# Middle attention: each tile's weighted sums issued one tile later, its maxima and exponentials one tile earlier

## The diff under test

On PE a tile's weighted sums are issued behind the next tile's transposes instead of behind its own, and the last tile's come after the loop. On ACT the next tile's exponentials come ahead of this tile's copy instead of behind it. On DVE the next tile's maxima come ahead of this tile's sums and copy, and a tile's `finish` comes behind the next tile's copy. The instructions, their operands, the buffers and the semaphores that they wait for are the same.

```diff
--- before.py
+++ after.py
@@ -688,6 +688,14 @@
                             t = mm([[SA, SB_], [QK2[:, 0, :], VPS]][i % 2][n][:, :], GQT[:, i * P:(i + 1) * P], GKT[:, n * 512:(n + 1) * 512], start=True, stop=True)
                         t.then_inc(g_s, 1)
 
+                    def weighted(i):
+                        pe.wait_ge(g_ptc, q * (2 * TPS) + 2 * i + 2)
+                        if i:
+                            pe.wait_ge(g_out, G + i)
+                        for k in range(TPS):
+                            t = mm(OUTP[:, 0:P], GPT[:, i % 2, k * P:(k + 1) * P], GV[:, k, :], start=(k == 0), stop=(k == TPS - 1))
+                        t.then_inc(g_av, 1)
+
                     scores(0)
                     for i in range(TPS):
                         if i + 1 < TPS:
@@ -700,12 +708,9 @@
                         for k in range(TPS):
                             t = tr([TPS_, PTB][k // 4][:, (k % 4) * P:(k % 4 + 1) * P], GP[:, i % 2, k * P:(k + 1) * P], IDF[:, :])
                         t.then_inc(g_pt, 1)
-                        pe.wait_ge(g_ptc, q * (2 * TPS) + 2 * i + 2)
                         if i:
-                            pe.wait_ge(g_out, G + i)
-                        for k in range(TPS):
-                            t = mm(OUTP[:, 0:P], GPT[:, i % 2, k * P:(k + 1) * P], GV[:, k, :], start=(k == 0), stop=(k == TPS - 1))
-                        t.then_inc(g_av, 1)
+                            weighted(i - 1)
+                    weighted(TPS - 1)
                     pe.wait_ge(g_out, G + TPS)
 
             pe.wait_ge(mask_ready, 2)
@@ -817,7 +822,7 @@
                     for n, bank in enumerate((QK2[:, 0, :], VPS)):
                         A(GQT[:, n * 512:(n + 1) * 512], bank[:, :], ACT.Copy).then_inc(g_projc, 1)
                     A(GV[:, 0:4, :], OUTP[:, :].rearrange("p (a b) -> p a b", a=4), ACT.Copy).then_inc(g_projc, 1)
-                    for i in range(TPS):
+                    def exponentials(i):
                         act.wait_ge(g_max, G + i + 1)
                         if i >= 2:
                             act.wait_ge(g_pt, G + i - 1)
@@ -826,6 +831,11 @@
                         for n in range(2):
                             e = A(GP[:, i % 2, n * 512:(n + 1) * 512], banks[n][:, :], ACT.Exp, bias=GMX[:, i % 2, 2:3], accum_out=GSUM[:, i % 2, n:n + 1])
                         e.then_inc(g_exp, 1)
+
+                    exponentials(0)
+                    for i in range(TPS):
+                        if i + 1 < TPS:
+                            exponentials(i + 1)
                         act.wait_ge(g_pt, G + i + 1)
                         if i >= 2:
                             act.wait_ge(g_av, G + i - 1)
@@ -1054,6 +1064,8 @@
 
                     row_max(0)
                     for i in range(TPS):
+                        if i + 1 < TPS:
+                            row_max(i + 1)
                         dve.wait_ge(g_exp, G + i + 1)
                         dve.tensor_tensor(GSUM[:, i % 2, 2:3], GSUM[:, i % 2, 0:1], GSUM[:, i % 2, 1:2], ALU.add).then_inc(g_tot, 1)
                         dve.wait_ge(g_tot, G + i + 1)
@@ -1064,9 +1076,9 @@
                         if i >= 2:
                             dve.wait_ge(g_av, G + i - 1)
                         dve.tensor_copy(GPT[:, i % 2, 512:1024], PTB[:, :]).then_inc(g_ptc, 1)
-                        if i + 1 < TPS:
-                            row_max(i + 1)
-                        finish(i)
+                        if i:
+                            finish(i - 1)
+                    finish(TPS - 1)
 
             outer_statistics(1)
             enter()
```

## The program it belongs to

```python
x = x + 0.5 * ffn_ref(layernorm(x))          # six layers, local attention in 16 heads
x = x + attn_ref(layernorm(x))               # the middle attention
x = x + 0.5 * ffn_ref(layernorm(x))          # the same six layers

def attn_ref(x):                             # x is (2, 1024, 128)
    q = einsum('bne,de->bnd', x, Wq)
    k = einsum('bne,de->bnd', x, Wk)
    v = einsum('bne,de->bnd', x, Wv)
    logits = einsum('bnd,bmd->bnm', q, k)    # 1024 x 1024 for each sequence
    score = softmax(logits, axis=-1) / sqrt(128)
    return einsum('bnm,bmv->bnv', score, v)
```

## Baseline

| | before |
|---|---|
| median of 3 runs | 3731.04 us (3729.94 to 3732.82) |
| the profiled execution: its own time | 3728.12 us |
| its span, mean granted clock | 3726.3 us, 0.984 |
| busy: PE, DVE, ACT, POOL | 3440.7 us (92%), 2920.8 us (78%), 2782.3 us (75%), 2371.4 us (64%) |
| first sequence's eight tiles, first scores to last `finish` | 1824.26 to 1872.25 us |
| second `finish` after the first, in both sequences | 5.43 us |

### Its profile

How to read it: one execution, slowest core, us unless ns; L and a number is a source line. 1 busy time by engine, 2 the same in 40 slices (tenths; PEclk the granted TensorE clock), 3 DMA queues, 4 the chain that set the end, 5 groups by cost and what they waited for, 6 DMA issues and landing times.

```text
span 3726.3 us, 175219 instructions
## 1 busy us (share of the span) xinstructions
PE 3440.7 (92%) x72227; PEld 2589.2 (69%) x72227; DVE 2920.8 (78%) x8497; ACT 2782.3 (75%) x10046; POOL 2371.4 (64%) x3082
## 2 busy tenths in 40 slices
PE   5999999999999999999768999999999999999997
PEld 4777776777777777776446777777777776777775
DVE  6887887887887888886457887887887887887884
ACT  3887887887887787787226887787887887887884
POOL 6775775675675676675006766766766765775662
PEclk9999999999999999999788999999999999999998
DMA  3001001000100100100001001001001001000000
GB/s 85 16 13 26 20 10 31 19 12 20 30 10 20 27 14 21 27 13 9 3 6 38 11 17 30 13 16 28 17 16 29 16 17 27 18 16 10 10 10 16
DMA packets 167544, 73.28 MB, mean 20 GB/s; under 512 B 117720, under 2 KB 164320, under 8 KB 166752
## 3 DMA queue, kind: packets, MB, share of 16 engines
q1 hardware_dynamic: 166752, 62.07, 6.8%
HBM read 35.81 MB, written 1.05 MB: 10 GB/s over the span
## 4 chain that ended last, share of the span: by engine, by line
PE 40%; ACT 26%; issue 13%; POOL 11%; DVE 10%; DMA 0%; SPq 0%; POOLq 0%; DVEq 0%; ACTq 0%
ACT PR L748 13%; PE b_v L656 8%; PE b_s L580 5%; PE b_out L619 5%; POOL QKR L431 4%; PE b_t L548 3%; PE b_qk L506 3%; ACT SQ L757 3%; PE b_qk L643 2%; PE b_s L600 2%; PE b_pt L534 2%; ACT GS L801 2%; ACT VR L732 2%; POOL QKR L438 2%; DVE b_s L885 2%
## 5 line engine op out<-in xcount | busy, mean ns | idle before, releaser
L748 ACT ACTIVATE PR<-b_s,BIAS,RN 128x64 f32<-128x64 f32 x3072 | 1214.6, 425 | 77.7 <-DVE BIAS L889 70.9
L431 POOL TENSOR_TENSOR QKR<-QKC,QKS 128x512 f32<-128x512 f32 x768 | 984.0, 1281 | 14.6 <-DVE QKS L912 12.3
L732 ACT ACTIVATE VR<-b_v 128x512 f32<-128x512 f32 x724 | 449.9, 621 | 561.6 <-PE b_v L656 561.6
L656 PE MATMUL b_v<-WVO,XTF 128*32 128x128 f32 x24576 | 832.8, 275 | 3.6 <-issue 2.0
L656 PEld LDWEIGHTS b_v<-WVO,XTF 128*32 128x32 f32 x24576 | 649.2, 110 | 127.8 <-issue 99.8
L425 POOL TENSOR_TENSOR PR<-PR,RSUM 128x256 f32<-128x256 f32 x768 | 473.1, 616 | 409.8 <-DVE RSUM L981 409.0
L748 ACT ACTIVATION_READ_ACCUMULATOR PR<-b_s,BIAS,RN 128x1 f32 x3072 | 694.5, 226 | 0.0
L910 DVE TENSOR_TENSOR QKC<-b_qk,TABC 128x512 f32<-128x512 f32 x768 | 527.4, 687 | 119.8 <-ACT SQ L757 61.6
L757 ACT ACTIVATE SQ<-b_qk 128x512 f32<-128x512 f32 x768 | 484.0, 630 | 75.4 <-PE b_qk L508 75.2
L442 POOL TENSOR_TENSOR XTL<-XTF,XTH 128x128 fp32r<-128x128 f32 x192 | 88.0, 458 | 686.3 <-ACT XTH L784 578.6
L948 DVE TENSOR_REDUCE SS<-SQ 128x8 f32<-128x512 f32 x768 | 519.0, 676 | 0.0
(11 more groups left out here) (143 smaller groups left out, 6007.6 us busy)
## 6 DMA issues: line engine op xcount, KB each, us to landing
WQR<-wqkv SPq DMA_DIRECT2D x48, 256.0 KB, 3.1
XSA<-X SPq DMA_DIRECT2D x384, 32.0 KB
XSA<-X SPq DMA_DIRECT2D x384, 31.8 KB
WVT<-wvt SPq DMA_DIRECT2D x12, 512.0 KB, 4.6
WO<-wo SPq DMA_DIRECT2D x12, 512.0 KB, 5.7
XSA<-X SPq DMA_DIRECT2D x336, 0.2 KB
W<-w SPq DMA_DIRECT2D x12, 341.0 KB, 3.2
W<-w SPq DMA_DIRECT2D x12, 128.0 KB
```

The costliest lines, as they stand in the source:

```text
L431: pool.tensor_tensor(QKR[:, n % QKR_RING, :], QKC[:, n % 2, :], QKS[:, n % 2, :], ALU.add).then_inc(rot_added, 1)
L656: last = mm(VPS[i * WIN:(i + 1) * WIN, w * P:(w + 1) * P], XTF[:, T % XTF_RING, w * WIN:(w + 1) * WIN], WVO[:, i, g, :], start=True, stop= ...
L732: A(VR[:, (s // GROUPS) % 2, s % GROUPS, :], VPS[:, :], ACT.Copy).then_inc(v_ready, 1)
L748: e = A(PR[:, s % 4, :, i, :], S2[:, s % 2, i * KEYS:(i + 1) * KEYS].rearrange("p (a b) -> p a b", a=2), ACT.Exp, bias=BIAS[:, s % 2, i:i ...
```

## Timing with the edit

The edit hardly moved the run time (-0.29%).

| | before | after |
|---|---|---|
| median, 9 runs each | 3729.86 us (3722.04 to 3732.82) | 3716.27 us (3715.10 to 3721.05) |
| ratio after / before | | 0.9971, 95% interval 0.9960 to 0.9981 |
| the profiled execution: time, span, mean granted clock | 3728.12, 3726.3 us, 0.984 | 3720.38, 3718.6 us, 0.981 |
| busy: PE, DVE, ACT | 3440.7, 2920.8, 2782.3 us | 3435.6, 2918.5, 2780.6 us |
| middle attention, first normalised rows to the statistics behind it | 1809.91 to 1933.66: 123.75 us | 1814.30 to 1924.24: 109.94 us |

The kernel is faster by 0.29% (0.19 to 0.40%), 10.8 us of 3730 by the ratio; the two medians stand 13.6 us apart. The instruction count is the same, 175219, and the busy times are nearly those of before: nothing was saved in work. The page of the whole span hides the change; the stage shows it, with 13.8 us less.

What follows compares the result with a forecast made beforehand. PE was taken to set the pace of a tile. Covering 6.3 us of waits a sequence, with edges about cancelling, gave 6.2 us for each of two sequences, say 12 in all: 3719 us expected, range 3715 to 3726.

Steps and rivals of the forecast that it cites:

- The main cause: In each attention tile PE idles once, ahead of the weighted sums; the change puts work under that 0.78 us wait.
- The size of the wait: PE's idle time ahead of the weighted sums: 0.78 us a tile, 6.3 us over eight tiles, leaving tiles of 4.65 us.
- The edges: At a sequence's ends: some 1.1 us waited before, against 0.4 us lost at the second tile and 0.8 at the last.
- The sum: Over the two sequences' tiles: 6.2 us saved in each, all on the path, 12.4 us, say 12.
- The room for the copy: ACT's copy behind the exponentials: done after about 3.9 us, bank needed again after 4.65 us, so about 0.7 us spare.
- the way to the other side: Copy over 0.8 us late for its bank: tiles of about 6 us, 9 us added, 3740 us; chance of slower 0.04.

## Looking back

### Why the prediction was right, with three sizes off

**The main cause, that PE's wait for the copies is covered.** The prediction held that PE sets the pace of a tile and stands idle only ahead of the weighted sums, and that the next tile's transposes would fill that. It was right. Before the change, all sixteen tiles waited there, 12.5 us in all; after, none does, and a tile takes 4.38 us instead of 5.43. The middle attention fell from 123.75 to 109.94 us, and the kernel from 3729.86 to 3716.27 us (ratio 0.9971, interval 0.9960 to 0.9981). With the sums deferred but maxima and exponentials left behind the copies a tile took 4.93 us and the kernel came out level with before (0.9994, 0.9984 to 1.0003): the wait was covered, PE waited for the next exponentials instead, and the half microsecond that a tile still gained was mostly lost again at the ends of the sequences, in part to a lower granted clock (0.52) behind the longest wait. With maxima and exponentials early but the sums not deferred it took 3764.73 us, because the sums then waited 2.85 us for a copy behind the exponentials; with exponentials that early the sums must be deferred. ACT's new order is not needed: with ACT alone put back the kernel took 3715.27 us, and as this differs from the run that was level only by DVE's early maxima, these are needed beside the deferred sums. Early maxima with ACT's old order and without the deferred sums were not run; that they bring nothing by themselves is not shown.

**The size of the wait, 0.78 us a tile, was too small.** A tile was said to come down to 4.65 us and came down to 4.38, so it gained 1.05 us. The idle time in the trace counts from the modelled end of the last transposes, and these ends lie past the moment at which PE could take the next instruction: after the change the sums start at 1860.77, while the row of the transposes before them ends at 1860.94. Start to start tells it: the sums began 1.82 us after the transposes before and 0.87 us after, 0.95 saved; and the sums to the next scores fell from 1.89 to 1.79 us, as the first weight load of the sums no longer stands in the open (before, load and first matmul both start at 1859.45; after, the load leads by 0.11 us). The Trainium skill (TensorE: Matmul & The Clock Gate, Step-by-step: what each phase is for) has it that a stream of matmuls hides the drain of each behind the next, while an isolated one pays for it. The trace is in keeping with that, with eight transposes in 0.87 us within the stream, and 1.07 us from their start until DVE and ACT could read them.

**The edges, said to cancel at 1.2 us against 1.1, did not.** At the second tile's transposes the prediction lost 0.4 us, where they would wait for ACT's copy. In the profile after the change nothing is lost there; in that of the kernel whose sums alternate between two banks, and which differs in nothing else, 0.41 us is, with the granted clock at 0.61 over the first scores. At the end two things were lost: the last transposes start 3.11 us after the sums before them began, which take 1.79, so 1.3 us and not 0.8 are lost; and the last sums start 0.7 us late, because all sums share the bank b_out and `finish` of the tile before (DVE's scaling) must read it first. That second wait the prediction lacked. Against this stand the 1.2 us that were lost ahead of the last transposes before the change (they start 3.06 us after the sums before them, which take 1.89). So the edges cost 0.8 us a sequence and not 0.1. With the sums of odd tiles in a second bank the last sums came 0.69 us earlier. The Trainium skill (Perfetto Trace Analysis, Matmul Optimizations) advises to use all eight PSUM banks, so that more instructions can run side by side. Here a second bank for the sums gave 0.69 us a sequence.

**The sum, 12.4 us.** From the first transposes to the end of its tiles a sequence fell from 41.82 to 34.33 us, so 7.5 us and not 6.2, 15.0 for both: eight waits of 1.05 us make 8.4, less 0.8 at the edges. About 1.1 of the 15.0 isn't seen in the stage, because the granted clock was low at other work. Before, it was 0.50 from 1812 to 1818 us, then 0.53 from 1825 to 1828, over the first scores; after, it was 0.50 from 1816 to 1825.5, over the projections, and 0.99 behind them. So the projections ahead of the tiles took 1.5 us longer in both sequences, and from the first scores to the first transposes it took 0.9 us less. That doesn't come from the change: with the same code ahead of the tiles, the first stretch from normalised rows to scores took 14.35 us in three of the eight profiles, that of before among them, and 15.04 to 15.93 us in the other five (15.83 after the change). So the stage gained 13.8 us. The 10.8 us of the ratio and the 13.6 us between the medians are both in keeping with it, as the rest of the kernel moves by several us from run to run: in eight profiles with the same code up to there the stage began anywhere between 1809.5 and 1814.7 us. The predicted 3719 us is 2.7 us off, and 1.2 of that is the time of before, which was 3731.04 us in three runs and 3729.86 in nine. That it came so close is luck in part: the wait taken too small and the edges taken too cheap made up for each other.

**The room for the copy, 0.7 us, and the way to the other side.** The fear was that ACT's copy, now behind the exponentials, would come too late for the bank's next transposes. In the trace it ends 0.54 us ahead of their matmuls; made 0.91 us longer, it cost 0.54 us in every second tile, so 0.37 us was to spare. That is less than predicted, mostly since the tile became 0.27 us shorter than thought (4.38 and not 4.65), but enough.

### What to carry to other kernels

Where one engine waits inside a repeated step for a copy of its own output, put the next step's independent work there; but follow the ring of dependences (here transposes, copy, maxima, exponentials, transposes) first, as a reordering on one engine alone only moves the wait. Size such a gap from start to start of the rows around it, against the same work where it runs without a gap, and not by the idle time alone. Then look at the drained end of the loop, where a single buffer costs again.

### What the runs showed of the hardware

- A PE that stands idle for part of each tile can pay twice. With about 3 us of idle time in a 7.5 us tile the granted clock fell to 0.58 and 0.62 in some of the 4 us windows and was 0.91 over a sequence. Of the 33 us by which the stage grew, the longer waits at full clock make 23 and the clock about 9, most of it in five tiles that took 9.16 us instead of 7.50. With the idle times of before and after (0.8 us in a tile, or none) it was 1.00 from the first transposes of a sequence to its last sums (before 1830.4 to 1871 us, after 1835 to 1868 us).
- A copy split on ACT is cheap: 128x512 from PSUM took 0.60 us in one piece, 0.77 us in four and 1.51 us in sixteen, so about 0.06 us for each further piece.
- The idle time that the trace gives ahead of a group of matmuls is less than what covering it is worth: 0.78 us in the rows, 1.05 us in the tile, here.
